# Gathering embedding rows into place, stacking the context products and ordering the tower's end by strips

**Trace summary.** How to read it: one execution, slowest core, us unless ns; L and a number is a source line. 1 busy time by engine, 2 the same in 40 slices (tenths; PEclk the granted TensorE clock), 3 DMA queues, 4 the chain that set the end, 5 groups by cost and what they waited for, 6 DMA issues and landing times.

```text
span 2092.6 us, 26712 instructions
## 1 busy us (share of the span) xinstructions
PE 2037.4 (97%) x8848; PEld 1654.4 (79%) x8848; DVE 1383.5 (66%) x1535; ACT 718.3 (34%) x966; POOL 154.6 (7%) x152
## 2 busy tenths in 40 slices
PE   7899999999999999999998999999999999999999
PEld 6778787788878888888776787877888788888887
DVE  4469788887256765656654698888862567566564
ACT  3233332333333333333432433333333332433333
POOL 5610000000000000000456000000000000000000
PEclk9999999999999999999998999999999999999999
DMA  6543333243233333233454333232332333233331
GB/s 207 157 135 101 114 97 119 82 131 93 80 118 94 111 93 118 91 112 101 133 167 136 119 101 121 90 121 91 120 100 73 121 95 114 93 111 94 117 91 41
DMA packets 70129, 230.23 MB, mean 110 GB/s; under 512 B 12494, under 2 KB 12814, under 8 KB 70076
## 3 DMA queue, kind: packets, MB, share of 16 engines
q1 hardware_dynamic: 61816, 208.55, 31.9%
q0 software_dynamic: 7488, 20.98, 3.2%
q10 hardware_dynamic: 772, 0.09, 0.0%
HBM read 229.36 MB, written 0.23 MB: 110 GB/s over the span
## 4 chain that ended last, share of the span: by engine, by line
PE 86%; DVE 5%; issue 4%; POOL 2%; ACT 1%; DMA 1%; another core or an unknown queue 0%; DVEq 0%; ACTq 0%; SPq 0%
PE main L309 25%; PE main L310 25%; PE main L311 25%; PE top L309 3%; PE top L310 3%; PE top L311 3%; POOL eo_b L300 2%; PE gps L344 1%; PE gps L346 1%; DVE w_lo L727 1%; DVE prod L798 1%; ACT w_hi L450 1%; DVE eo_b L798 1%; DVE act_lo L734 1%; DVE slots L871 1%
## 5 line engine op out<-in xcount | busy, mean ns | idle before, releaser
L309 PE MATMUL main<-act_hi,w_hi 128*128 128x512 f32 x2568 | 1008.7, 393 | 38.6 <-DVE w_lo L727 17.0
L310 PE MATMUL main<-act_lo,w_hi 128*128 128x512 f32 x2568 | 1005.6, 392 | 1.6 <-issue 1.5
L311 PE MATMUL main<-act_hi,w_lo 128*128 128x512 f32 x2568 | 1005.0, 391 | 0.7 <-issue 0.5
L450 ACT ACTIVATE w_hi<-raw 128x1024 fp32r<-128x1024 f32 (+1 forms) x360 | 380.5, 1057 | 1185.6 <-PE main L311 1032.6
L727 DVE TENSOR_TENSOR w_lo<-raw,w_hi 128x1024 fp32r<-128x1024 f32 (+1 forms) x360 | 438.6, 1218 | 513.8 <-ACT w_hi L450 471.0
L309 PEld LDWEIGHTS main<-act_hi,w_hi 128*128 128x128 f32 x2568 | 485.6, 189 | 161.6 <-issue 25.1
L311 PEld LDWEIGHTS main<-act_hi,w_lo 128*128 128x128 f32 x2568 | 485.6, 189 | 103.5 <-issue 1.4
L310 PEld LDWEIGHTS main<-act_lo,w_hi 128*128 128x128 f32 x2568 | 485.8, 189 | 101.4 <-issue 1.3
L804 DVE TENSOR_TENSOR slots<-slots,prod 128x1024 f32<-128x1024 f32 (+1 forms) x200 | 244.6, 1223 | 6.2 <-DVE prod L798 0.5
L300 POOL DMA_INDIRECT eo_b<-in_tbl,idx x144 | 150.5, 1045 | 992.8 <-DVE slots L804 889.7
L798 DVE TENSOR_TENSOR prod<-eo_sh,gate_b 128x1024 f32<-128x1024 f32 x136 | 165.7, 1218 | 3.8 <-DMA gate_b<-gates_dram 2.8
(11 more groups left out here) (69 smaller groups left out, 589.5 us busy)
## 6 DMA issues: line engine op xcount, KB each, us to landing
raw<-in_w SPq DMA_DIRECT2D x320, 512.0 KB
gate_b<-gates_dram SPq DMA_DIRECT2D x34, 512.0 KB, 4.5
raw<-in_w_top SPq DMA_DIRECT2D x32, 512.0 KB
gate_b<-gates_dram SPq DMA_DIRECT2D x16, 256.0 KB, 3.3
eo_b<-in_tbl,idx POOLq DMA_INDIRECT x144
raw<-in_w_top SPq DMA_DIRECT2D x4, 256.0 KB
gates_dram<-logit_t SPq DMA_DIRECT2D x18, 12.0 KB
gw_raw<-in_g_w SPq DMA_DIRECT2D x16, 16.0 KB
```

Source lines behind the costliest of these rows:

```text
L309: nc.tensor.matmul(dst, lhs_hi, rhs_hi, start=start, stop=False)
L310: nc.tensor.matmul(dst, lhs_hi, rhs_lo, start=False, stop=False)
L311: return nc.tensor.matmul(dst, lhs_lo, rhs_hi, start=False, stop=stop)
L450: nc.scalar.activation(w_hi[0:parts, slot, 0:cols], raw[0:parts, rawslot, 0:cols], ACT.Copy)\
```

**Timings so far.**

| what | value |
|---|---|
| time, median of 3 runs | 2078.37 us |
| the profiled execution's own time | 2094.69 us |
| its span in the profile | 2092.6 us |
| TensorE matmul busy | 2037.4 us, 97% |
| VectorE busy | 1383.5 us, 66% |
| ScalarE busy | 718.3 us, 34% |
| GpSimd busy | 154.6 us, 7% |
| mean granted TensorE clock | 0.989 |
| DMA | 230.23 MB, mean 110 GB/s |
| chain that ended last | TensorE 86%, VectorE 5%, issue 4%, GpSimd 2% |

**Task.**

```python
e = stack([tbl_f[ids[:, f]] for f in range(5)], axis=1)        # 1024 x 5 x 1024
def ple_layer(x, W, b, Gw, Gb, Gsw=None, Gsb=None):
    eo = relu(einsum('bed,edh->beh', x[:, EXPERT_IN_IDX, :], W) + b)   # inputs 0,0,1,1,2,2,3,3,4,4
    gates = softmax(einsum('btd,tdk->btk', x[:, :4, :], Gw) + Gb)
    task_out = einsum('btk,btkh->bth', gates, eo[:, SEL, :])   # two own experts and the two shared ones
    if Gsw is None:
        return task_out
    gs = softmax(x[:, 4, :] @ Gsw + Gsb)
    return concatenate([task_out, einsum('be,beh->bh', gs, eo)[:, None, :]], axis=1)
z = ple_layer(ple_layer(e, W0, b0, G0w, G0b, Gs0w, Gs0b), W1, b1, G1w, G1b).reshape(1024, 4096)
h = concatenate([z, dense_ctx], axis=1)                        # dense_ctx: 1024 x 16
y = relu(relu(h @ W_top1 + b_top1) @ W_top2 + b_top2) @ W_top3 # 4112x512, 512x256, 256x1
```

**Change tried.**

- The gathers write into the `slots` chunk of their own table, and VectorE transposes each 128x1024 block in place; the activation's rounding and subtraction read a strip k of the turned rows at a stride. Each gather waits for a given unit to be done (`begin`), and in the second half for the old contents to be read. The turns are spread over named slots of the first step, the first two task steps, and for the second half also the last task step of layer 1 in the first half.
- In VectorE's slot 1 of a step, the split of the weights stands before the gate's shift.
- The products with the 16 context features use one stack of 48 partitions (low weights by high context, high by high, high by low), 4 matmuls for a half in place of 12 in two units of their own; they are put into unit 14 of layer 1's shared step.
- At the kernel's end, relu of the first tower layer's strips 0 to 2 and their hand-over are put ahead of the last strip's, and the splits of W_top2 take only the columns used.
- VectorE's loop over the first three tasks of layer 0 is written out.

```diff
             for h in range(HALVES):
-                if h:
-                    pool.wait_ge(pair_done, h * PAIRS)
-                for g in range(0 if h else NBT, ROWSETS):
-                    t, bt = rows(g)
-                    if set_no(h, g) >= 2 and g >= 2:
-                        pool.wait_ge(x_done, set_no(h, g) - 1)
-                    for s in range(Q4):
...
-                            stage(g)[:, s, :], None, tables[t].rearrange("v (q n) -> (v q) n", q=Q4),
-                            bass.IndirectOffsetOnAxis(ap=idx[:, c:c + 1], axis=0)).then_inc(x_in[g % 2], 16)
+            begin = ({0: (0, 1, 2, 4), 1: (5, 6, 8, 9), 2: (10, 12, 13, 14),
+                      3: [U_T0 + u for u in (0, 3, 6, 9)]},
+                     {T: [U_T1 + u for u in (0, 2, 4, 6)],
+                      0: [U_T1N + STEP + MT1 + u for u in (0, 3, 6, 9)],
+                      1: [U_T1N + 2 * (STEP + MT1) + u for u in (0, 3, 6, 9)],
+                      2: [later + u for u in (1, 3, 5, 7)], 3: [later + u for u in (9, 10, 12, 13)]})
+                for t in X_ORDER[h]:
+                    if h:
+                        pool.wait_ge(act_lo_rdy, read[t] * KT)
+                    for bt in range(NBT):
+                        turn = x_turn(h, t)
+                        if turn:
+                            pool.wait_ge(x_in[bt], 16 * Q4 * turn)
+                        if begin[h][t][bt]:
+                            pool.wait_ge(unit_done, begin[h][t][bt])
+                        for s in range(Q4):
...
+                                x_rows(t)[:, at:at + D // Q4], None, tables[t].rearrange("v (q n) -> (v q) n", q=Q4),
+                                bass.IndirectOffsetOnAxis(ap=idx[:, c:c + 1], axis=0)).then_inc(x_in[bt], 16)
...
-            def transpose_rows(h, g):
-                t, bt = rows(g)
-                dve.wait_ge(x_in[g % 2], 16 * Q4 * (set_no(h, g) // 2 + 1))
-                for s in range(Q4):
-                    at = bt * P + s * 32
-                    ins = nc.vector.transpose(slots[:, t * KT:(t + 1) * KT, at:at + 32], stage(g)[:, s, :])
-                ins.then_inc(x_done, 1)
+            def turn_rows(h, t, bt):
+                dve.wait_ge(x_in[bt], 16 * Q4 * (x_turn(h, t) + 1))
+                rows = x_rows(t)[:, bt * D:(bt + 1) * D]
+                nc.vector.transpose(rows, rows).then_inc(x_done, 1)
...
                 for j in range(1, STEP - 1):
+                    split_lo(U + j + 1, (j + 1) % 2, (off + j + 1) % RAW, V + (off + j + 1) // RAW)
                     if j == 1 and gates:
                         shifted(*gates)
-                    split_lo(U + j + 1, (j + 1) % 2, (off + j + 1) % RAW, V + (off + j + 1) // RAW)
-                    if j == 1 and gates:
                         gate_rows(*gates)
...
-                    if x is not None:
-                        for _ in range(2 if j in (10, 14) else 1):
-                            transpose_rows(x, next(sets))
+                    for which in x.get(j, ()):
+                        turn_rows(*which)
...
+            turns = ({"A": {3: [(0, 0, 0)], 4: [(0, 0, 1)], 5: [(0, 0, 2)], 7: [(0, 0, 3)],
+                            8: [(0, 1, 0)], 9: [(0, 1, 1)], 11: [(0, 1, 2)], 12: [(0, 1, 3)]},
+                      0: {1: [(0, 2, 0), (0, 2, 1)], 2: [(0, 2, 2), (0, 2, 3)]},
+                      1: {1: [(0, 3, 0), (0, 3, 1)], 2: [(0, 3, 2), (0, 3, 3)]},
+                      "L": {**{j: [(1, T, j // 2 - 1)] for j in (2, 4, 6, 8)},
+                            **{j: [(1, 0, j - 9)] for j in (9, 10, 11, 12)}}},
+                     {"A": {1: [(1, 1, 0), (1, 1, 1)], 2: [(1, 1, 2), (1, 1, 3)],
+                            **{j: [(1, 2, j // 2 - 2)] for j in (4, 6, 8, 10)}},
+                      0: {1: [(1, 3, 0), (1, 3, 1)], 2: [(1, 3, 2), (1, 3, 3)]}})
...
+            def dense_sums(h):
...
+                    pe.wait_ge(dense_rdy, 2 * (h + 1))
+                    for m in range(MT1):
+                        nc.tensor.matmul(top[m][:, :], dense_k[:, m * P:(m + 1) * P], dense_k[:, TOP1:TOP1 + N],
+                                         start=True, stop=False)
...
-                for d in range(2):
-                    U = u0 + U_DENSE + d
-                    pe.wait_ge(hi_split, U + 1)
-                    pe.wait_ge(lo_split, U + 1)
-                    for c in range(2):
-                        w = slice(c * P, (c + 1) * P)
-                        mm = three(top[2 * d + c][:, :], w_hi[0:DENSE, d, w], w_lo[0:DENSE, d, w],
-                                   w_hi[0:DENSE, d, TOP1 // 2:DENSE_COLS], w_lo[0:DENSE, d, TOP1 // 2:DENSE_COLS], True, False)
...
-            tower_slots(U, U // RAW, off, None, None, last=True)
-            first_sums(HALVES - 1)
-            S, U = s0 + HALF_STEPS, U + MT1
-            first_outputs(HALVES - 1, S, main + gps)
-            act.wait_ge(unit_done, U)
-            split_hi(1, (off + 1) % RAW, U // RAW + (off + 1) // RAW)
-            second_outputs(HALVES - 1, U, main + gps)
+            for m in range(MT1 - 1):
+                act.wait_ge(unit_done, U + m + 1)
+                if m < MT1 - 2:
+                    split_hi(m % 2, (U + m + 2) % RAW, (U + m + 2) // RAW)
+                else:
+                    split_hi(0, (U + MT1) % RAW, (U + MT1) // RAW, cols=2 * TOP2)
+                first_sum(m)
+            for k in range(MT1 - 1):
+                first_output(h, S, k)
+            act.wait_ge(unit_done, U + MT1)
+            split_hi(1, (U + MT1 + 1) % RAW, (U + MT1 + 1) // RAW, cols=2 * TOP2)
+            first_sum(MT1 - 1)
+            first_output(h, S, MT1 - 1)
+            second_outputs(h, U + MT1, main + gps)
```

More of the change, by code:

```diff
@@ L54 @@
 GROWS, GCOL = 6, 32
-DENSE_COLS = TOP1 // 2 + N
+STACK = 3 * DENSE
+DENSE_HOST = STEP - 2
 Q4 = 4
@@ L116, in build @@
         raw_in = [sem(f"raw_in{i}") for i in range(RAW)]
-        dctx_in = [sem(f"dctx_in{i}") for i in range(2)]
+        dense_in = sem("dense_in")
+        dense_hi = sem("dense_hi")
+        dense_rdy = sem("dense_rdy")
         gw_in = sem("gw_in")
         ident_rdy = sem("ident_rdy")
-        x_in = [sem(f"x_in{i}") for i in range(2)]
+        x_in = [sem(f"x_in{i}") for i in range(NBT)]
         idx_rdy = sem("idx_rdy")
@@ L151, in build, with x_turn, x_rows, x_strip @@
         y_rdy = sem("y_rdy")
+        dense_raw = eo_b[0:STACK, 0:2, :].rearrange("p a n -> p (a n)")
         block = ctx.enter_context(nc.Block())
[L155 to L165, removed]
+        SUBS = NBT * Q4
+        X_ORDER = ((0, 1, 2, 3), (T, 0, 1, 2, 3))
+        def x_turn(h, t):
+            return h * len(X_ORDER[0]) + X_ORDER[h].index(t)
+        def x_rows(t):
+            return slots[:, t * KT:(t + 1) * KT, :].rearrange("p k n -> p (k n)")
+        def x_strip(chunk, k):
+            return slots[:, bass.ds(chunk, KT), :].rearrange("p a n -> p (a n)")\
+                .rearrange("p (s k c) -> p s k c", s=SUBS, k=KT)[:, :, k, :]
+        def as_subs(strip):
+            return strip.rearrange("p (s c) -> p s c", s=SUBS)
         whole = [eo_sh[:, 2 * i:2 * i + 2, :].rearrange("p a n -> p (a n)") for i in range(NBT)]
@@ L491, in step @@
                         gate_slot(j, *gates)
+                    if j == DENSE_HOST - 4 and dense_of is not None:
+                        act.wait_ge(dense_in, 16 * (dense_of + 1))
+                        nc.scalar.activation(dense_k[:, :], dense_raw, ACT.Copy).then_inc(dense_hi, 1)
             def dest_wait(dest, u):
@@ L519, in biases, with change @@
                 return lambda u: tile[:, bass.ds(first + u, 1)]
-            def change(U, V, off, dest, bias, S, chunk, shared=None):
+            def change(U, V, off, dest, bias, S, chunk, shared=None, x=None):
                 act.wait_ge(unit_done, U - 1)
@@ L533, in change @@
                 else:
-                    hand_over(S, chunk, range(KT), U)
+                    if x is not None:
+                        act.wait_ge(x_done, x)
+                    hand_over(S, chunk, range(KT), U, x=x is not None)
                 act.wait_ge(unit_done, U)
@@ L599, in result, with tower_slots @@
                 act.wait_ge(y_out, 16 * (h + 1))
-            def tower_slots(U, V, off, S, chunk, needs=None, last=False):
+            def tower_slots(U, V, off, S, chunk, needs=None, last=False, x=False):
                 for j in (1, 2):
@@ L612, in tower_slots @@
                     act.wait_ge(*needs)
-                hand_over(S, chunk, range(KT), U + 4)
+                hand_over(S, chunk, range(KT), U + 4, x=x)
                 act.wait_ge(unit_done, U + 4)
@@ L633, in _ @@
                 (first, u0), (sf, s0), q0, p0 = places(h), steps(h), h * GATED, h * PAIRS
-                v0 = u0 // RAW
+                v0, off = u0 // RAW, u0 % RAW
                 dest, bias = shared_dest({0: [(pair_done, p0)]} if h else {}), biases(bias0, 0)
@@ L642, in task0 @@
                     dest, bias = task_dest(t, S, Pb), biases(bias0, STEP + t * STEP)
```

(78 more changed lines are left out.)

99 lines of the change are left out of this document (63 added, 36 removed).

**Effect.** Change in run time: -1.6%.

The kernel after takes 2046.22 us, the median of 4 runs (2042.90 to 2046.87); the kernel before took 2078.76 us beside it. The ratio is 0.9839, 95% interval 0.9822 to 0.9856: 32.5 us, or 1.6%, faster. The profiled execution of after took 2042.9 us, span 2041.1 us.

The account below looks back on a forecast made before the run. TensorE, busy 97% of the span, was taken to set the end. Gains of 13, 7, 5, 9, 2 and 0 us sum to 36 us profiled, taken as 32 us unprofiled: 2046 us, range 2029 to 2064.

Parts of the forecast that it names:

- The sum of 36 us: Total gain over all priced stretches of the kernel, claimed for a profiled run: 36 us.
- First step of half one: From 25 to 150 us, where VectorE turns staged rows: 13 of the 17.6 us lost are taken back.
- First step of half two with the second tower layer: From 1080 to 1130 us, 7 of 8.8 us taken back; from 1130 to 1200 us, 5 of 14.6.
- Context products: Stacking leaves 8 of 24 context matmuls: 3.6 us, plus their 2.1 us wait and late hand-over 3 us; 9 in all.
- the wait and the late hand-over: At the context matmuls: a 2.1 us wait and the late hand-over beside them, 3 us, both saved.
- The end of the tower: In the last 53 us, the strip-wise end gives 2 of the 6.4 us lost.
- Split before gate work against double turns in three task steps: Earlier weight splits shorten 17.0 us of split waits, but double turns take about as much: 0.
- The step to the timed runs: Whole kernel: unprofiled time is 16 us below profiled, some losses are smaller there, so 32 us instead of 36.
- The other side: Paced gathers arrive late in crowded task steps; about 24 turns cost 1.5 us each: 2093 us; slower 0.07.

**Why the prediction was right.**

I had forecast 2046 us and 2046.22 came out. The kind of gain was right; that the number agrees to 0.2 us is luck, since two errors of about 15 us met.

**The main cause, as forecast in kind: VectorE no longer waits for gathers.** With the old staging areas and turns put back, and the rest of the change kept, the kernel took 2064.3 us, so about 18 of the 32.5 us, give or take 5, are the gathers' and turns'. Before, two staging areas made GpSimd stop until a turn had freed one (12.30 us at the start), and its gathers then came too late in most slots: in a second profile of the unchanged kernel, VectorE waited 29.9 and 29.1 us for them in the first steps of the two halves, 12 and 14 times, with weight splits behind it in the queue, and TensorE for VectorE. In the slots all gathers have a place of their own. The first steps fell from 102.1 to 92.0 and from 111.0 to 99.7 us.

**Wrong in the means.** I had put this gain on three things: half of the turns moved to later steps, each gather begun three units early, and the second half's first turns moved forward. The first is not needed: with all 16 turns packed back into the first step, and the gathers issued as early as the slots allow, the kernel took 2040.3 us. That run also takes table 0's turns back from the end of half one, so of the third only the four turns of table 4 are left, which I take to give the 3.3 us told below. The second is half right. The pacing does not matter (unpaced, 2043.6 us), but the lead does: with 12 gathers begun three units later the kernel took 2051.0 us in a single run. What pays is that each gather has a place of its own and can be issued well ahead of its turn.

**The sum of 36 us.** I had it from a profile whose execution was 15 us too long (the second profile of the unchanged kernel has a span of 2077.3 us, not 2092.6), nearly all of it in the very steps that I priced. Between that profile and after lie 51.5 us, so my terms fell 15 us short of it. Against the second profile of before (2077.3 us) they are 36 against 36.2, by terms:

- First step of half one: 13 forecast, 10.1 measured. TensorE's waits for splits and activations there, 7.5 us, went to none; the rest, 2.6 us, is TensorE's busy time, with a granted clock of 0.97 before and 0.99 after. Up to about 3 us of the 10.1 may come from ScalarE, which now waits for table 0's turns and not for all 16 before it rounds the next input: with the turns packed into this step, the last one ends 3.2 us after ScalarE has begun.
- First step of half two with the second tower layer: 7 + 5 = 12 forecast, 11.3 measured. I had said that the second tower layer keeps most of its loss. It did not: in the second profile TensorE waited 4.6 us for its input, which ScalarE held back until the last turns, late for their gathers, were done. With the old staging put back that wait returned (4.5 us).
- Context products: 9 forecast, 11.5 measured. I had put 3.6 us on the 16 matmuls: doing 12 a half in the new place gave 3.7 us of busy time back, 0.23 each, and 4.5 us with the idle time beside them. The mis-sized term is the wait and the late hand-over, 5 us forecast: the remaining 7.0 us are less idle time (6.3 us before, 3.2 after, over both halves) and matmuls at half the granted clock behind the waits.
- The end of the tower: 2 forecast, 2.7 measured. The 2.2 us wait for an activation part is gone.
- Split before gate work against double turns in three task steps: 0 forecast, a loss of 3.5 us measured (277.5 to 279.6, 275.7 to 277.1). This is the term that failed. With the turns packed into the first step instead, these stretches took 276.8 and 275.4 us, and with the old staging put back, 275.7 and 276.0. So the double turns cost 4.5 to 5 us, and 1 to 1.5 is left as the earlier split's.
- Not counted: the towers at the end of half one, 137.8 to 134.5 us. Four turns there stood before the activations' low parts, and TensorE waited 2.6 us for one of these; that is 3.3 us for the gain. With the old staging put back the stretch took 137.0 us.

These terms make 35.4 us; the other 0.8 is spread over the rest. VectorE's loop over three tasks, which the change wrote out, was not tried by itself; the 15.6 us that the change keeps with the old staging put back are about what the context products, the end and the earlier split come to, which leaves little for it.

**The step to the timed runs.** I had taken 4 us off because the unprofiled time lay 16 us below the profiled one. In truth nearly all of that gap was in the priced stretches, and the better step would have been to price their losses 15 us smaller; that my terms were short by as much made up for it. What is left between the 36.2 us of the two profiles and the timed 32.5 is mostly that after's profiled execution, 2042.9 us, was the fastest of its four, 3.3 us below their median.

**The other side.** I had feared late gathers inside crowded steps, 24 turns at 1.5 us, 2093 us. No gather was late: VectorE's idle time before its turns is 0.0 us in after. With 12 gathers started only in the slot of their turn, the kernel took 2051.0 us in a single run: 4.8 us above the median and 7.8 us of span above the fastest execution of after, so 0.4 to 0.65 a turn.

On TensorE's clock, the second profile of before shows both levels: matmuls every 0.23 us at a granted clock of 1.00, and every 0.43 us at 0.50 from 582.0 to 587.5 us. It fell while TensorE waited 1.0 us in the context stage, behind six context matmuls of 16 rows; in after, with stacked matmuls of 48 rows and no wait around them, the granted clock from 555 to 572 us is 1.00. The Trainium skill, "TensorE: Matmul & The Clock Gate", section "Part 1: The HAM clock gate", says that the clock is passed in full or halved, 2.4 or 1.2 GHz, according to how busy the engine has been. The trace agrees on the two levels, with grants of 1.00 and 0.50.

**What to carry to other kernels.**

Where a gather is paced by a small staging buffer that an in-order engine frees, look first for a place where the data can land for good and be worked on there; here that was worth about 18 of 2079 us, and neither the pacing nor the spreading of the work was needed, but a lead over the turn was. Before pricing a stretch from one profile, compare that execution's own time with the timed runs: where it is longer, the surplus may sit in exactly the stretches that look worth fixing. Price a late arrival in a queue by the slack behind it, not by its length: here 32.9 us of waiting in a row of crowded slots cost 8.2 us, and 19.9 us, two units apart, 0.7.

**What the runs showed of the hardware that I had not expected.**

The first profile of before has waits that no other profile here shows. Around the first of them its timeline reads (TensorE, then ScalarE):

```profile
54.29 0.39 PE L311 MATMUL main<-act_hi,w_lo 128*128 128x512 f32 x1
58.86 0.77 PE L309 MATMUL main<-act_hi,w_hi 128*128 128x512 f32 x1 [4.18 <-DVE w_lo L727]
```

```profile
56.33 1.06 ACT L450 ACTIVATE w_hi<-raw 128x1024 fp32r<-128x1024 f32 x1 [10.86 <-remote]
```

ScalarE's split needed only a unit whose last matmul had started at 48.85 us and weights that had been asked for at 31.23 us, and yet it began 7 us later, 1 us after a run of 16 gather issues had ended; "remote" means that its release is none that the profile can name. I took long runs of issues for the cause. The kernel after with its gathers unpaced, 64 issues in a run, and the second profile of before, with 56, show no such wait, so that does not hold; what it was in that one execution stays open.

Turning a set of rows in place by one transpose of 128x1024 takes 1.22 us; four of 128x256 took 0.41 each and, overlapping, 1.42 together. A gather of 128 KB cost GpSimd 0.95 us and 0.30 us to the next, and landed in 2.7 to 5.9 us, median 3.4, in the first step of before's second profile. By the Trainium skill, "DMA: Bandwidth & Descriptors", section "Anatomy of one DMA — SWDGE (gpsimd) path", such a transfer takes 2.0 us and its bytes at 436 GB/s, an estimate of 2.3 us. Here it took longer, with weights streaming in beside it, and the measurement decides; whether the stream is the reason no run shows.
